# An audio tower on one core: scores of several heads in one PSUM bank, the causal mask added on TensorE, and other transfers and orders

### Which function is being tuned?

```python
def alibi_bias(num_heads, seq_len):
    pos = jnp.arange(seq_len, dtype=jnp.float32)
    dgrid = pos[None, :] - pos[:, None]
    slopes = 2.0 ** (-8.0 / num_heads * (jnp.arange(num_heads, dtype=jnp.float32) + 1.0))
    bias = slopes[:, None, None] * dgrid[None, :, :]
    return jnp.where(dgrid[None, :, :] > 0, -jnp.inf, bias)
...
scores = jnp.einsum('bhqd,bhkd->bhqk', q, k) * scale
scores = scores + alibi_bias(H, L)[None]
attn = jax.nn.softmax(scores, axis=-1)
ctx = jnp.einsum('bhqk,bhkd->bhqd', attn, v)
```

### What does the change do?

Scores of four heads (first query tile) or two heads (second) of the last attention stand side by side in one S bank; the third tile keeps one head per bank. The mask is no longer added by VectorE: a rounded unit matrix times a rounded mask is accumulated into the 126 columns of each diagonal block, one product per bank. One maximum over the last axis per bank follows. A spill writes two halves instead of three copies, the weights' rows are permuted on the host (`by_four`) so that four heads' values of one dimension lie one after the other in DRAM, and each of a fill's three transfers then reads one run of four heads per partition. The small constants are laid out anew and their loads become steps of the plan; the plan's model prices transfers by bytes through one ring, and the orders of all engines and the slots follow from it.

```diff
+def together(p, i):
+    return (4, 2, 1)[i] if p == FIN else 1
...
-            add(("spill", J, m), "sp", 1.6, [("ql", J, m)], lag=3.0, drop=[("b", k)])
+            add(("spill", J, m), "sp", .95, [("ql", J, m)], kb=376, drop=[("b", k)])
...
+            if e == "sp":
+                ring = max(ring, now + us + LAND) + s.kb / KB_US
+                lag = ring - now - us + .5
...
-                    for r, part in enumerate((b_hi, b_lo, b_hi) if x == 0 else (b_hi, b_hi, b_lo)):
-                        sp.dma_start(to[half, r, x], part[n][:].bitcast(F32)).then_inc(sems[f"spilled{n}"], 16)
+                    for r, part in enumerate((b_hi, b_lo)):
+                        sp.dma_start(to[half, 2 * x + r], part[n][:].bitcast(F32)).then_inc(sems[f"spilled{n}"], 16)
...
-                    of = scr[(NB * J[0] + J[1]) % SCRATCH][half].rearrange("r x (j d) t -> r d (x j) t", j=4)
-                    for r in range(3):
-                        sp.dma_start(qk_st[n][d * r:d * r + d].rearrange("p x j t -> p (x j) t").bitcast(F32),
-                                     of[r, at:at + d]).then_inc(sems[f"st_in{n}"], 16)
+                    of = scr[(NB * J[0] + J[1]) % SCRATCH][half].rearrange("r (d j) t -> d r (j t)", j=4)
+                    for r, (q, k_) in enumerate(((0, 2), (1, 2), (0, 3))):
+                        sp.dma_start(qk_st[n][d * r:d * r + d].rearrange("p x j t -> p x (j t)").bitcast(F32),
+                                     of[at:at + d, q:k_ + 1:k_ - q]).then_inc(sems[f"st_in{n}"], 16)
...
-                    pe.matmul(bank(*k)[0:TT, 0:cols], q_st[n][0:MROW, j, TT * i:TT * i + TT],
-                              k_st[n][0:MROW, j, 0:cols], start=True, stop=True).then_inc(sems["s_full"], 1)
+                    w = together(p, i)
+                    for x in range(w):
+                        mm = pe.matmul(bank(*k)[0:TT, cols * x:cols * (x + 1)],
+                                       q_st[n][0:MROW, j + x, TT * i:TT * i + TT], k_st[n][0:MROW, j + x, 0:cols],
+                                       start=x == 0, stop=p != FIN)
+                    if p == FIN:
+                        q0 = TT * i // 2 * 2
+                        mm = pe.matmul(bank(*k)[0:TT, 0:w * cols].rearrange("p (x n) -> p x n", x=w)[:, :, q0:q0 + TT + 1],
+                                       unit_r[0:TT, 0:TT], mask_r[0:TT, i % 2, None, :].to_broadcast([TT, w, TT + 1]),
+                                       start=False, stop=True)
+                    mm.then_inc(sems["s_full"], 1)
...
-                    to = nmx[n][0:TT, 4 * i + j:4 * i + j + 1]
-                    if U[0][0] != FIN:
-                        dve.tensor_reduce(to, bank("S", *at)[0:TT, 0:T], AX.X, ALU.max, negate=True
-                                          ).then_inc(sems["s_max"], 1)
-                    else:
-                        cols = TT * (i + 1)
-                        dve.tensor_tensor_reduce(
-                            out=bank("S", *at)[0:TT, 0:cols], in0=bank("S", *at)[0:TT, 0:cols],
-                            in1=mask[0:TT, T - cols:T], scale=-1.0, scalar=3e38, op0=ALU.add, op1=ALU.min,
-                            accum_out=to).then_inc(sems["s_max"], 1)
+                    w = together(U[0][0], i)
+                    n_, cols = (TT * (i + 1), (TT * (i + 1) + 1) // 2 * 2) if U[0][0] == FIN else (T, TP)
+                    dve.tensor_reduce(nmx[n][0:TT, 4 * i + j:4 * i + j + w],
+                                      bank("S", *at)[0:TT, 0:w * cols].rearrange("p (x n) -> p x n", x=w)[:, :, 0:n_],
+                                      AX.X, ALU.max, negate=True).then_inc(sems["s_max"], 1)
...
+    def by_four(a):
+        a = np.asarray(a)
+        return a.reshape(-1, 4, 32, *a.shape[1:]).swapaxes(1, 2).reshape(a.shape)
```

More of the change, by code:

```diff
@@ L110, in __init__, with add @@
         self.eng, self.us, self.lag, self.job, self.mode = eng, us, lag, job, mode
-        self.needs, self.behind, self.take, self.drop = [], [], [], []
+        self.needs, self.behind, self.take, self.drop, self.kb = [], [], [], [], 0
 def network():
     steps = {}
-    def add(key, eng, us, needs=(), behind=None, lag=None, take=(), drop=(), mode=None):
+    def add(key, eng, us, needs=(), behind=None, lag=None, take=(), drop=(), mode=None, kb=0):
         s = steps[key] = Step(eng, us, LAG[eng] if lag is None else lag, job, mode)
-        s.needs, s.take, s.drop = list(needs), list(take), list(drop)
+        s.needs, s.take, s.drop, s.kb = list(needs), list(take), list(drop), kb
+        if eng == "sp":
+            s.lag = LAND + kb / KB_US + .5
         s.behind = [] if behind is None else [behind]
         return key
+    for what, kb in (("row", 896), ("rank", 4), ("ali", 635)):
+        job = (what, 0)
+        add(job, "sp", 1.4 if what == "row" else .5, kb=kb)
     split = {}
@@ L128, in network @@
         rows, n = WAT[name][2], (kts[1] - kts[0]) * (cols[1] - cols[0])
-        add(("wl", c), "sp", .5, lag=2.2 + n * 512 / 180e3, take=[("pt", ("w", c))])
+        add(("wl", c), "sp", .5, kb=n * rows / 256, take=[("pt", ("w", c))])
         add(("wh", c), "act", .15 + n / 1200, [("wl", c)])
@@ L139, in network @@
             split[name].append(
-                add(("bd", c), "dve", .2 if f1 else .6, [("bm", c)],
+                add(("bd", c), "dve", .2 if f1 else .6, [("bm", c), ("row", 0)],
                     drop=[("bank", ("bm", c, 0))] + ([] if f1 else [("rt", ("lnb", c)), ("bank", ("bm", c, 1))])))
@@ L146, in network @@
         if p == 0:
-            add(("xin", J), "sp", .5, lag=3.0, take=[("h", (J, "x"))])
+            add(("xin", J), "sp", .5, kb=375, take=[("h", (J, "x"))])
             add(("xhi", J), "act", .75, [("xin", J)], take=[("a", (J, 0)), ("x", J)])
@@ L163, in network @@
                          drop=[("b", ("up", J, m)) for m in range(MT)] if i == NT - 1 else [])
-                x.append(add(("dn", J, i), "dve", dve_us(D), [k], drop=[("bank", k)]))
+                x.append(add(("dn", J, i), "dve", dve_us(D), [k, ("row", 0)], drop=[("bank", k)]))
         else:
-            x = [add(("xld", J), "sp", .5, [("xst", (p - 1, s))], lag=3.0, take=[("x", J)])] * NT
+            x = [add(("xld", J), "sp", .5, [("xst", (p - 1, s))], kb=384, take=[("x", J)])] * NT
         def norm(w, x):
@@ L209, in network @@
             U, half = (J, g), g * 2 // G
[L210 to L213, removed]
-                    k = "S", U, j, i
[L215 to L219, removed]
+            add(("fill", U), "sp", 2.0 if fin else 1.4,
+                [("spill", J, half), ("spill", J, half + 2)] + [("ali", 0)] * fin,
+                ("fill", (J, g - 1)) if g else None, kb=600 if fin else 1128, take=[("qk", U)])
+            top = []
+            for i in range(NT):
+                w, n = together(p, i), TT * (i + 1) if fin else T
+                for j in range(0, 4, w):
+                    k = "S", U, j, i
+                    add(k, "pe", w * (pe_us(n) + .03) + (.21, .118, .107)[i] * fin, [("fill", U)], take=[("bank", k)])
+                    top.append(add(("mx", U, j, i), "dve", .14 + w * n / 960, [k], drop=[("bank", k)]))
+            add(("nm", U), "pe", .35, top, take=[("bank", ("nm", U))])
             for r in range(2):
@@ L272, in network @@
             p1 = add(("gate", J), "pe", .35, [("sc", J)], take=[("bank", ("gate", J))], drop=[("rt", ("sc", J))])
-            add(("gt", J), "dve", 1.15, [("gate", J)], drop=[("bank", ("gate", J))])
+            add(("gt", J), "dve", 1.15, [("gate", J), ("rank", 0)], drop=[("bank", ("gate", J))])
             if sort:
-                add(("hst", J), "sp", .7, [("ln", J, 1, i) for i in range(NT)], lag=3.0, drop=[("h", (J, 1))])
-                add(("xst", J), "sp", 1.0, [("xb", J, 1), ("gt", J)], lag=3.0, drop=[("x", J)])
+                add(("hst", J), "sp", .95, [("ln", J, 1, i) for i in range(NT)], kb=375, drop=[("h", (J, 1))])
+                add(("xst", J), "sp", 1.4, [("xb", J, 1), ("gt", J)], kb=387, drop=[("x", J)])
                 continue
@@ L285, in network @@
                         steps["mo", J, i, e].behind.append(("mo", J, i, e - 1))
-            add(("xst", J), "sp", .5, [("mo", J, i, NE // 2 - 1) for i in range(NT)], lag=3.0, drop=[("x", J)])
+            add(("xst", J), "sp", .95, [("mo", J, i, NE // 2 - 1) for i in range(NT)], kb=375, drop=[("x", J)])
     job = ("moe", -1)
     kept = [(x, (FIN, s)) for s in range(NS) for x in ("xst", "hst")]
-    add(("sld", 0), "sp", 1.5, kept, lag=3.0, take=[("pt", ("sort", 0)), ("h", ("sort", 0))])
+    add(("sld", 0), "sp", 1.4, kept, kb=415, take=[("pt", ("sort", 0)), ("h", ("sort", 0))])
     add(("run", 0), "dve", 4.0, [("sld", 0)])
@@ L513, in tower_kernel @@
         vec = sb("vec", [128, 32], F32)
-        const = sb("const", [128, 128 + T + 96 + 7 * D + 12 * HAVE["qk"]], F32)
-        nm_at = [128, 140 + T, 248 + T, 260 + T + 7 * D]
+        const = sb("const", [128, 7 * D + 12 * HAVE["qk"] + 96], F32)
```

(50 more changed lines are left out.)

46 lines of the change are left out of this document (24 added, 22 removed).

### What did one profiled run look like?

The page is one execution under the profiler, slowest core; times in us unless marked ns, Lnnn a source line. Parts: engine busy times, 40 slices in busy tenths (PEclk is TensorE's granted clock), DMA queues, the critical chain, the costliest instruction groups (busy, mean ns, idle before and its releaser), DMA issues.

```text
span 2320.6 us, 42351 instructions
## 1 busy us (share of the span) xinstructions
PE 2062.3 (89%) x15446; PEld 1524.1 (66%) x15446; DVE 1527.8 (66%) x4596; ACT 1190.2 (51%) x2668; POOL 633.1 (27%) x649
## 2 busy tenths in 40 slices
PE   4899999999998898899999779999999899886878
PEld 4877777776776566666666557666666666674656
DVE  5666776766777477666776567666666566773646
ACT  2356555554554565555655446556556555424341
POOL 3212232322221021121111122222222222245675
PEclk9899999999998898989999889999999999977999
DMA  3654536363654528545646466566566666535532
GB/s 112 190 131 114 153 85 158 88 174 101 167 156 142 129 88 215 153 136 145 162 127 180 97 156 154 116 127 127 117 130 136 118 121 117 105 91 116 130 113 66
DMA packets 199930, 304.19 MB, mean 131 GB/s; under 512 B 22638, under 2 KB 181103, under 8 KB 199531
## 3 DMA queue, kind: packets, MB, share of 16 engines
q1 hardware_dynamic: 190779, 276.36, 49.6%
q0 software_dynamic: 8944, 25.11, 3.8%
HBM read 164.47 MB, written 140.65 MB: 131 GB/s over the span
## 4 chain that ended last, share of the span: by engine, by line
PE 57%; DMA 18%; DVE 10%; issue 4%; SPq 4%; ACT 3%; POOL 3%; POOLq 0%; DVEq 0%; ACTq 0%
PE ps L955 23%; PE ps L1119 8%; DMA xres<-xkeep 8%; PE ps L1061 7%; PE ps L1089 7%; PE ps L1123 7%; DMA xkeep<-xres 2%; DMA scr<-b_lo 2%; DVE const L1563 2%; SPq L884 2%; PE ps L1030 2%; DVE ps L1567 2%; DMA qk_st<-ali 2%; DMA qk_st<-scr 1%; SPq L870 1%
## 5 line engine op out<-in xcount | busy, mean ns | idle before, releaser
L1340 ACT ACTIVATE stage<-ps 125x375 f32<-125x375 f32 (+1 forms) x1216 | 533.8, 505 | 302.8 <-PE ps L1089 290.1
L1061 PE MATMUL ps<-qk_st 96*125 96x376 f32 (+2 forms) x1536 | 450.1, 352 | 54.9 <-DVE const L1563 28.8
L1563 DVE TENSOR_REDUCE const<-ps 125x1 f32<-125x375 f32 x768 | 390.6, 541 | 134.7 <-PE ps L1061 130.9
L1567 DVE CUSTOM_DVE_ANT_0 ps<-ps,const 125x125 f32<-125x125 f32 (+2 forms) x768 | 309.4, 436 | 197.2 <-PE ps L1061 195.4
L1089 PE MATMUL ps<-qk_st 100*125 100x376 f32 (+2 forms) x1536 | 386.0, 340 | 8.6 <-ACT qk_st L1327 5.4
L1061 PEld LDWEIGHTS ps<-qk_st 96*125 96x125 f32 x1536 | 268.6, 195 | 170.5 <-issue 67.7
L1119 PE MATMUL ps<-stage,vs 125*32 125x375 f32 (+2 forms) x3072 | 301.3, 466 | 13.2 <-POOL stage L1814 8.4
L1089 PEld LDWEIGHTS ps<-qk_st 100*125 100x125 f32 x1536 | 251.2, 193 | 92.6 <-issue 40.6
L1123 PE MATMUL ps<-stage,const 125*32 125x375 f32 (+2 forms) x3072 | 289.4, 450 | 0.0
L1762 POOL TENSOR_TENSOR a_lo<-rt,a_hi 128x375 fp32r<-128x375 f32 x96 | 96.3, 1003 | 550.8 <-ACT a_hi L1278 550.6
L955 PE MATMUL ps<-w_hi,a_lo 128*125 128x256 f32 (+1 forms) x672 | 214.1, 319 | 24.0 <-DVE const L1563 17.4
(11 more groups left out here) (133 smaller groups left out, 3385.6 us busy)
## 6 DMA issues: line engine op xcount, KB each, us to landing
scr<-b_hi SPq DMA_DIRECT2D x384, 188.0 KB, 2.5
qk_st<-scr SPq DMA_DIRECT2D x192, 376.0 KB
scr<-b_lo SPq DMA_DIRECT2D x192, 188.0 KB, 2.7
qk_st<-scr SPq DMA_DIRECT2D x192, 188.0 KB
xkeep<-xres SPq DMA_DIRECT2D x32, 384.0 KB
xres<-xkeep SPq DMA_DIRECT2D x32, 384.0 KB, 7.2
hn<-xT_dram SPq DMA_DIRECT2D x16, 375.0 KB, 4.8
keep<-hn SPq DMA_DIRECT2D x12, 360.0 KB
```

The lines of the kernel that those rows point to most:

```text
L1061: pe.matmul(bank(*k)[0:TT, 0:cols], q_st[n][0:MROW, j, TT * i:TT * i + TT], k_st[n][0:MROW, j, 0:cols], start=True, stop=True).then_inc(se ...
L1340: act.activation(pt[SLOT["pt", (U, kt)]][0:TT, j:j + w, q0:T], src[:, :, q0 % 2:q0 % 2 + T - q0], ACT.Exp, scale=SCALE[p]).then_inc(sems[" ...
L1563: dve.tensor_reduce(to, bank("S", *at)[0:TT, 0:T], AX.X, ALU.max, negate=True).then_inc(sems["s_max"], 1)
L1567: dve.tensor_tensor_reduce(out=bank("S", *at)[0:TT, 0:cols], in0=bank("S", *at)[0:TT, 0:cols], in1=mask[0:TT, T - cols:T], scale=-1.0, sca ...
```

### How long did it take before?

| quantity | value |
|---|---|
| time, median of 3 | 2312.03 us |
| profiled execution's own time | 2322.32 us |
| its span | 2320.6 us |
| PE busy | 2062.3 us (89%), 15446 products |
| DVE busy | 1527.8 us (66%) |
| ACT busy | 1190.2 us (51%) |
| POOL busy | 633.1 us (27%) |
| mean granted TensorE clock | 0.936 |
| DMA packets; bytes | 199930; 304.19 MB |
| under 2 KB | 181103 packets |

### Faster or slower?

Change in run time: -3.5%.

The changed kernel takes 2234.02 us (median of 4 runs, 2232.11 to 2240.78) against 2312.44 us: the ratio is 0.9652, with a 95% interval of 0.9626 to 0.9678. It is faster by 3.5%, some 78 us. The profiled execution took 2235.16 us, its span is 2233.4 us; the one before took 2322.32 us with a span of 2320.6 us, so the two traces differ by 87 us where the medians differ by 78.

A forecast was written before the change was run, and what follows sets the result against it. TensorE was taken to set the pace in the last attention. From 2312 us, plus 15 for the mask and minus 64 for transfers gave about 2264 us, range 2195 to 2340, with 0.60 for faster by over 1%.

The forecast's parts named there:

- plus 15 us for the mask on TensorE: Last attention: 448 mask products added to TensorE, 35 us exposed less 20 us of waiting saved, so plus 15 us.
- minus 64 for the transfers: All three attentions: spills fall from 576 to 384 and fills read 6 KB runs instead of 1.5 KB, minus 64 us.
- 52 less 25 and 39: Chain: a quarter off sync queue, b_lo stores and fills (52 us), less 25 for other waits; xkeep transfers save 39.
- one of its two halves: Stores and loads of xkeep, 10% of the chain or 232 us: a sixth saved, 39 us.
- The orders: All engines' orders, made again throughout: no term of their own, said to widen the range more than any term.
- 55 us of products, 35 of them exposed: Last attention: 448 products at 0.122 us each load TensorE by 55 us; its idle time takes some, 35 us exposed.
- VectorE's relief: Last attention: 768 masked steps (309.4 us) replaced by 448 maxima (267 us); the 42 us saved lie mostly off the path.
- Fewer hand-overs through the S banks: Last attention: seven hand-overs instead of twelve through two S banks shorten the way to row maxima, saving 20 us of waiting.
- The fuller TensorE: Last attention: TensorE sets the pace, busy 185.36 and 182.47 us of two 200 us stretches, against VectorE's 131.52 and 124.73.
- The strongest way to the other side: All 55 us of products show, saved transfer waits reappear on TensorE, only some 20 us are kept: 2347 us.

### Why was the prediction right?

The main cause first: two things made the gain, the new spills and fills and the new orders, and it took both. With the old spills and fills put back and every compute engine's order kept, the changed kernel lost 1.2 points (ratio to the kernel before 0.9771 against 0.9652). With the new transfers kept and the orders made with the plan's old prices it lost 2.0 points (0.9855).

- Where the transfers act: ahead of the last attention. With the old ones its start moves from 1265.5 to 1307.5 us, and the last store of xkeep, the end of the two passes before it, from 1346.9 to 1389.3 us; behind that store nothing changes (886.5 and 887.1 us).
- Where the orders act: on both sides. With the old prices that store comes at 1369.7 us, 23 us later, and what follows it takes 916.7 us, 30 us more. The start of the last attention moves by 33 us, but some 14 of them (an estimate from 92 products) are work that the new order leaves for later.

The forecast was plus 15 us for the mask on TensorE and minus 64 for the transfers, together 2264 us; 2234.02 were measured. (Its transfer terms, 52 less 25 and 39, add up to 66 and not 64.) That it came within 30 us is in part luck: it took too much for the transfers and nothing for the orders, and the two errors offset each other. Transfers (28 to 42 us), orders (about 47 us by the old prices) and mask products (17 to 19 us lost) together explain some 57 to 71 of the 78 us; no run says where the rest belongs.

- The transfers. The forecast took 64 us off for them. By the two runs it is 28 to 42 us: 0.9771 less 0.9652 is 1.2 points, 28 us, and adding them alone to the kernel before gave a ratio of 0.982, 42 us. The direction was right, the size too large, and one of its two halves was mostly wrong. The forecast let the traffic saved shorten the stores and loads of xkeep by a sixth, 39 us. With the new transfers in the old orders these loads landed after a median of 7.1 us instead of 7.2, and VectorE waited 99.8 us for them instead of 109.4. With the new orders and the old transfers the wait was 45.3 us, with both new 22.3. It is mostly where the load stands in the order that ends this wait. What the transfers did shorten is the fill's wait for its spill: 67.4 us of the sync engine's queue before, 29.4 us with the new transfers alone (43.0 with the new orders alone), and 44.2 us when the changed kernel, with 22.0, wrote three copies again.
- The orders. The forecast gave them no term, only a wider range. This is its weakest step: they are a term as large as the transfers. In the trace of before VectorE waited 109.4 us for xkeep in 27 waits of up to 14.7 us, and these loads took 2.8 us at the least and 7.2 in the median to land. That trace alone does not tell a late issue from a crowded queue; the runs did. With the new transfers and orders made with the old prices the loads landed after a median of 3.3 us, and VectorE still waited 77.0 us.
- The mask on TensorE. The forecast had 55 us of products, 35 of them exposed, and 20 us back from fewer hand-overs, plus 15 in sum. In an unchanged order the products cost 17 to 19 us, uncertain by some 9: without them 0.957, with the old masked VectorE steps in the same shared banks 0.9578, with them 0.9652. The sign was right and the exposed part about half of what was booked: TensorE's busy time grew by 47 us (2021.2 to 2068.2) for 19 us of time, 40% exposed against 35 of 55 booked. That the sum of plus 15 lies near the 17 to 19 is chance, since the 20 us taken off it are not shown. VectorE's relief was worth nothing that the intervals show, as forecast: 46.5 us more of busy VectorE moved the ratio from 0.957 to 0.9578.
- Fewer hand-overs through the S banks, booked at 20 us. Not shown. With one set of prices, one head per bank with the mask on VectorE is slower than the changed kernel (0.984 against 0.9652); with one price of the plan moved, the ring's speed from 285 to 270 KB per us, it is faster (0.9672 against 0.9803). With orders made with the old prices, the kernel before with the new transfers, one head per bank, lies at 0.982 and the changed kernel at 0.9855. A remade order moves these kernels by 1.5 to 1.7 points, and what the shared banks are worth could not be told apart from that.
- The fuller TensorE. The reading that it sets the pace in the last attention, from 185 of 200 us busy, was too strong. When the 448 products went, 60% of their busy time was no gain, and the same stretches in other orders ran at 180 to 196 us busy. The Trainium skill says of this ("Trainium Kernel Development and Optimization", Performance Expectations) that the busy time of matmuls is a bad metric for nearness to the limit, because they are pipelined, and that MFU (the share of peak arithmetic) and the busy share of weight loads are good ones. The traces agree as far as they go: at 89% busy the kernel before still had 3.5% to give, and from 1500 to 1700 us busy time rose from 185 to 195 us while the products rose from 1638 to 1859 and the weight loads from 133 to 153 us, at a clock of 0.96 before and 1.00 after.

The strongest way to the other side, all 55 us of products exposed and the saved transfer waits turned into waits on TensorE (2347 us, itself outside the stated range to 2340), did not come: 19 us were exposed.

Two things stay open. The price list of the plan was changed in several places at once, and which of the new prices (the shared ring, the time of ScalarE, the starts of the weights) makes the two passes end earlier was not tried; nor were the loads of the small constants as steps of the plan tried alone. And the part of the gain behind the two passes belongs to this one set of orders. With the new transfers the last store of xkeep came at 1331.5, 1338.2, 1338.6, 1341.2, 1346.9 and 1347.2 us with the new list, in four sets of orders, and at 1368.1 and 1369.7 us with the old list, one profiled execution each. What follows that store scatters: 870 us without the mask, 872 with the old masked steps in the shared banks, 887 in the changed kernel, 890 and 936 with one head per bank, 933 in the changed kernel with the price moved. So the 59 us ahead of the store, or more, came with every set of the new list that was tried, and the 28 us behind it are in part the luck of one set.

### What carries over to other kernels?

When a change remakes a static order along with something else, give the order a term of its own and time it apart: put the other part into an unchanged order, or remake the order twice with one price slightly moved, since a verdict on one order holds for that order alone. Look in the trace for waits on transfers that last several times the least time to landing, and ask whether an earlier issue would end them; here the new order took 64 to 78 us off such waits and less traffic 10 to 23 us. When a mark in the trace moves, count the work done up to it: the order may have moved the mark and not the work. Work added to a nearly full engine cost less than its busy time (19 us for 47), and 46 us more on an engine beside the path cost nothing that the intervals show.

### What did the runs show of the hardware that was not expected?

- Runs of 6 KB instead of 1.5 KB saved little engine time at equal bytes: 275.06 MB on the queue of the sync engine took 49.8% of a span of 2276.4 us (1134 us of sixteen engines' time) with short runs and 47.4% of 2254.1 us (1068 us) with long ones, with 191081 and 135785 packets. Fewer bytes did more: 238.09 MB took 43.4% of 2233.4 us, 969 us.
- The masked VectorE step and the read of its accumulator overlap with the step behind them. In the kernel before the step's record has a mean of 436 ns and the read a median of 142 ns, and yet all 768 steps come to 309.4 us of busy time, 403 ns each; at 1601.02 us of that trace a read and the next masked step start together.
- The 448 mask products, each with its own load of weights, took 105 ns of busy TensorE each (47 us over 448), although their records have a median of 226 ns. The ends of these records are modelled.
